# Stacked attention scores with K and Q projected one pipeline step ahead

## The edit

K and Q get a pipeline stage of their own (`p`), one step before attention, so that there are 68 steps instead of 67. K is projected in slot 0 into `b_pt` and Q in slot 1 into `b_ct`. Both, hi and lo, are written to DRAM and read back as stacked operands: for a pair of heads, `q_st` has on its partitions the 32 rows of Q hi, Q hi and Q lo, and `k_st` the block diagonals of K hi, K lo and K hi, with zeros in the last 32 partitions. One matmul of 256 columns then gives two heads with all three terms. The mask is added after the two matmuls of a quad. Small operands (`rsm`, `rT`, `pick`, `lT`, `wparts`, `wT`, `sel`) are padded with zeros to 128 rows or columns. Two of the eight copies of transposed probabilities go from VectorE to ScalarE, `hb` gets a second buffer, and several operations move to other slots.

```diff
+TERMS = ((0, 0), (0, 1), (1, 0))
...
-        pick_r = sb("pick_r", [HEADS, KT, P], F32R)
-        sel_b = sb("sel_b", [PARTS * E, E, P], BF16)
+        pick_r = sb("pick_r", [P, KT, P], F32R)
+        sel_b = sb("sel_b", [P, E, P], BF16)
...
+            def step(e, p, a, f, c, odd):
+                if p is not None:
+                    if later(p):
+                        sp.wait_ge(st_ready, at(p - 1, STACK, STACK))
+                    sp.wait_ge(k_ready, at(p, KT, KT))
+                    sp.dma_start(k_rows.rearrange("c t p n -> p (c t) n"),
+                                 kT.rearrange("p c t n -> p (c t) n")).then_inc(k_out, 16)
+                    sp.wait_ge(q_ready, at(p, KT, KT))
+                    sp.dma_start(q_rows.rearrange("c t p n -> p (c t) n"), ...).then_inc(q_out, 16)
...
-                        sp.dma_start(kbd[DK * j:DK * j + DK, :, :, :, j, :]..., kT[DK * j:DK * j + DK]...)
+                if p is not None:
+                    if later(p):
+                        sp.wait_ge(s_done, at(p - 1, STEPS, STEPS))
+                    sp.wait_ge(k_out, at(p, 16, 16))
+                    for i, (_, part) in enumerate(TERMS):
+                        for b in range(2):
+                            r = 2 * DK * i + DK * b
+                            sp.dma_start(k_st[r:r + DK, :, b, :].bitcast(F32),
+                                         k_rows[part].rearrange("t (u b r) n -> b r (t u) n", b=2, r=DK)[b]).then_inc(st_ready, 16)
+                    sp.wait_ge(q_out, at(p, 16, 16))
+                    for i, (part, _) in enumerate(TERMS):
+                        r = 2 * DK * i
+                        sp.dma_start(q_st[r:r + 2 * DK].bitcast(F32),
+                                     q_rows[part].rearrange("t (u r) n -> r (t u) n", r=2 * DK)).then_inc(st_ready, 16)
...
             def scores(a, q):
                 s, c = divmod(q, QUADS)
                 if q == 0:
-                    pe.wait_ge(q_ready, at(a, KT, KT))
-                    pe.wait_ge(kbd_ready, at(a, KBD, KBD))
+                    pe.wait_ge(st_ready, at(a, STACK, STACK))
                 if q >= 2:
                     pe.wait_ge(exp_done, at(a, 4 * STEPS, 4 * (q - 1)))
-                pe.matmul(b_s[q % 2][:], ident_b[:], mask_b[:].unsqueeze(1).broadcast_to([P, 4, P]), start=True, stop=False)
-                t, heads = c // 2, slice(c % 2 * 4, c % 2 * 4 + 4)
-                m = passes(b_s[q % 2][:], [x[:, t, SEQ * s:SEQ * s + SEQ] for x in qT],
-                           [kbd[:, part, s, t, heads, :]... for part in range(2)], start=False)
+                elif later(a):
+                    pe.wait_ge(exp_done, at(a - 1, 4 * STEPS, 4 * (STEPS - 1 + q)))
+                for i in range(2):
+                    pe.matmul(b_s[q % 2][:, GT * i:GT * i + GT], q_st[:, 2 * c + i, SEQ * s:SEQ * s + SEQ],
+                              k_st[:, 2 * c + i, :, SEQ * s:SEQ * s + SEQ], start=(i == 0), stop=False, skip_group_check=True)
+                pe.matmul(b_s[q % 2][:], ident_b[:], mask_b[:].unsqueeze(1).broadcast_to([P, 4, P]), start=False, stop=True,
+                          skip_group_check=True).then_inc(s_done, 1)
...
                         for s in range(GS):
-                            m = pe.transpose(b_m[:, GT + E * s:GT + E * s + E], lT[:, SEQ * s:SEQ * s + SEQ],
-                                             ident_f[0:E, 0:E])
+                            m = pe.transpose(b_m[:, GT + SEQ * s:GT + SEQ * s + SEQ], lT[:, SEQ * s:SEQ * s + SEQ],
+                                             ident_f[:])
...
-                    if e is not None:
-                        if t == 9:
-                            pe.wait_ge(zT_ready, at(e, 1, 1))
-                            project(1, b_s[1]).then_inc(k_done, 1)
...
-                    if e is not None and t == 9:
-                        project(0, b_s[0]).then_inc(q_done, 1)
+                        if t == 9:
+                            spread(g, 0)
...
+                    if p is not None and t == 0:
+                        pe.wait_ge(zT_ready, at(p, 1, 1))
+                        project(1, b_pt).then_inc(k_done, 1)
+                    if p is not None and t == 1:
+                        if f is not None:
+                            pe.wait_ge(vs_ready, at(f, 1, 1))
+                        project(0, b_ct).then_inc(q_done, 1)
+                    if e is not None and t == 12:
+                        pe.wait_ge(z_ready, at(e, GS, GS))
+                        pose(z, b_pt).then_inc(z_posed, 1)
```

More of the change, by code:

```diff
@@ L40 @@
 TOP_K = 6
+PAIRS = HEADS // 2
+TERMS = ((0, 0), (0, 1), (1, 0))
 FS = 256
@@ L68, in later, with beyond @@
     return not (isinstance(g, int) and g == 0)
+def beyond(g, n):
+    return not (isinstance(g, int) and g < n)
 def build(nc, ids, table, base_pe, gamma, beta, wq, bq, wk, bk, wv, bv, wo, bo,
@@ L153, in build @@
         rs1, rs2, rs3 = (sb(n, [P, GS]) for n in ("rs1", "rs2", "rs3"))
-        zT, qT = pair("zT", [P, KT, GT]), pair("qT", [P, KT, GT])
-        kT = early_view(2, GS, KT, SEQ)
-        kbd = sb("kbd", [P, 2, GS, KT, HT, SEQ], F32R)
+        zT = pair("zT", [P, KT, GT])
+        qT = sb("qT", [P, 2, KT, GT], F32R)
+        kT = early_view(2, KT, GT)
+        q_st = sb("q_st", [P, PAIRS, GT], F32R)
+        k_st = sb("k_st", [P, PAIRS, 2, GT], F32R)
+        q_rows = nc.dram_tensor("q_rows", (2, KT, P, GT), F32, kind="Internal").ap()
+        k_rows = nc.dram_tensor("k_rows", (2, KT, P, GT), F32, kind="Internal").ap()
         v_s = late_view(GS, D)
@@ L162, in build @@
         nm = sb("nm", [P, STEPS, 4])
-        sm, rsm = sb("sm", [P, GS, HEADS]), sb("rsm", [P, GS, HEADS])
+        sm, rsm = sb("sm", [P, GS, HEADS]), sb("rsm", [P, GS, P])
         pr = early_view(PRS, 4, SEQ)
         pT = [early_view(4, SEQ), early_view(4, SEQ), late_view(4, SEQ)]
-        rT = pair("rT", [HEADS, GT])
+        rT = pair("rT", [P, GT])
         cu = early_view(GS, KT * SEQ)
@@ L228, in build @@
         ROUTE = 12
-        KBD = 16 * HT
+        STACK = 16 * 3 * len(TERMS)
         W_LOADS = 16 * 28
         def bodies(step, eng):
[L235 to L244, removed]
+            step(0, None, None, None, None, 1)
+            step(1, 0, None, None, None, 0)
+            step(2, 1, 0, None, None, 1)
+            step(3, 2, 1, 0, None, 0)
+            for p in range(3, groups - 2):
+                step(p + 1, p, p - 1, p - 2, p - 3, p % 2)
+            step(groups - 1, groups - 2, groups - 3, groups - 4, groups - 5, groups % 2)
+            step(None, groups - 1, groups - 2, groups - 3, groups - 4, (groups - 1) % 2)
+            step(None, None, groups - 1, groups - 2, groups - 3, groups % 2)
+            step(None, None, None, groups - 1, groups - 2, (groups - 1) % 2)
+            step(None, None, None, None, groups - 1, groups % 2)
         def has_next(e):
@@ L257, in ffn_steps, with keep_pT @@
                     yield f, n
+        def keep_pT(copy, eng, a, q):
+            eng.wait_ge(p_posed, at(a, STEPS, q + 1))
+            if q >= PTS:
+                eng.wait_ge(pv_done, at(a, OCTS, (q - PTS) // 2 + 1))
+            elif later(a):
+                eng.wait_ge(pv_done, at(a - 1, OCTS, OCTS))
+            copy(pT[q % PTS].rearrange("p j n -> p (j n)"), b_pt[:]).then_inc(pT_ready, 1)
         block = ctx.enter_context(nc.Block())
@@ L276, in _ @@
                 load_chunk(c, c % RING)
-            def step(e, a, f, c):
+            def step(e, p, a, f, c, odd):
[6 more added lines that the diff above has]
+                    sp.wait_ge(q_ready, at(p, KT, KT))
+                    sp.dma_start(q_rows.rearrange("c t p n -> p (c t) n"),
+                                 qT[:].bitcast(F32).rearrange("p c t n -> p (c t) n")).then_inc(q_out, 16)
                 if c is not None:
@@ L346, in scale_h, with residual @@
                     pool.tensor_tensor(h[:], h[:], beta_s[:].unsqueeze(1).broadcast_to([P, GS, D]), ALU.add).then_inc(h_ready, 1)
[L348 removed]
+            def residual(g, odd):
                 pool.wait_ge(h_ready, at(g, 1, 1))
[L351 to L353 removed]
+                if beyond(g, 2):
+                    pool.wait_ge(h1_ready, at(g - 2, 1, 1))
+                pool.tensor_tensor(hb[odd], h[:], bo_s[:].unsqueeze(1).broadcast_to([P, GS, D]), ALU.add).then_inc(hb_ready, 1)
             def weigh(f, u):
@@ L374, in step @@
                             weigh(g, n)
-                    if t == 1 and has_next(e):
+                    if t == 2 and has_next(e):
                         gather(e + 1)
@@ L378, in step @@
                         rstd(f, mean3, GS, mv3, ve3, rs3, var3, rstd3, 1, slice(0, GS))
-                    if a is not None and t == 3:
-                        residual(a)
+                    if p is not None and t == 3:
+                        residual(p, odd)
                     if e is not None:
@@ L456, in high_part, with squash, step @@
```

(126 more changed lines are left out.)

200 lines of the change are left out of this document (77 added, 123 removed).

## The computation

```python
h = layernorm(dequantised_table[ids] + base_pe) * gamma + beta
z = _layernorm(h)
q, k, v = z @ Wq.T + bq, z @ Wk.T + bk, z @ Wv.T + bv      # 16 heads of 16
scores = einsum('bqhd,bkhd->bhqk', q, k) / 4
scores = where((j <= i) & (j >= i - 128), scores, -10000.0)
attn = softmax(scores) + 1e-9
h = h + (attn @ v).reshape(B, S, 256) @ Wo.T + bo
z2 = _layernorm(h)
w = top 6 of softmax(z2 @ router_w)
h = h + sum_e w_e * ((silu(z2 @ w_gate_e) * (z2 @ w_up_e)) @ w_down_e)   # 8 experts, width 128
      + shared expert of width 256 (two units of 128)
```

## Where the time went without the edit

| | before |
|---|---|
| time, median of 3 runs | 3303.26 us (3301.93 to 3304.97) |
| profiled execution: its time / span of its profile | 3306.04 us / 3304.2 us |
| granted TensorE clock, mean | 0.995 of full |
| busy share of the span: PE, PEld | 91%, 80% |
| busy share: DVE, ACT, POOL | 77%, 54%, 44% |
| share of the chain that ended last on PE | 89% |

### Its profile

The page is one execution under the profiler, slowest core; times in us unless marked ns, Lnnn a source line. Parts: engine busy times, 40 slices in busy tenths (PEclk is TensorE's granted clock), DMA queues, the critical chain, the costliest instruction groups (busy, mean ns, idle before and its releaser), DMA issues.

```text
span 3304.2 us, 72843 instructions
## 1 busy us (share of the span) xinstructions
PE 2998.6 (91%) x25346; PEld 2630.9 (80%) x25346; DVE 2553.4 (77%) x5949; ACT 1790.9 (54%) x6982; POOL 1458.5 (44%) x1938
## 2 busy tenths in 40 slices
PE   0008999999999999999999999999999999999998
PEld 0006888888888888888888888888888888888887
DVE  8986777777777777777777777777777777777774
ACT  1004565566555655565556555655565555555653
POOL 3002444445444544454445444444444444444543
PEclk9999999999999999999999999999999999999998
DMA  8741011101110111011111111111101110111010
GB/s 301 238 162 27 21 24 24 27 21 24 24 27 21 24 26 25 21 23 27 24 23 22 27 24 24 20 27 24 25 19 27 24 26 18 27 24 26 19 20 11
DMA packets 115567, 129.16 MB, mean 39 GB/s; under 512 B 13404, under 2 KB 103660, under 8 KB 115204
## 3 DMA queue, kind: packets, MB, share of 16 engines
q1 hardware_dynamic: 99488, 101.84, 13.7%
q0 software_dynamic: 6144, 16.79, 1.8%
q10 hardware_dynamic: 9572, 5.91, 0.7%
HBM read 74.15 MB, written 16.78 MB: 28 GB/s over the span
## 4 chain that ended last, share of the span: by engine, by line
PE 89%; ACT 1%; DVE 1%; issue 1%; POOL 0%; SPq 0%; DMA 0%; POOLq 0%; DVEq 0%
PE b_g L845 11%; PE b_g L847 9%; PE b_g L846 9%; PE b_pt L878 7%; PE b_s L846 5%; PE b_s L845 5%; PE b_s L847 5%; PE b_y L845 5%; PE b_y L846 5%; PE b_y L847 4%; PE b_ct L894 4%; PE b_s L864 4%; PE b_m L1014 3%; PE b_m L845 2%; PE b_ct L995 1%; PE b_m L846 1%
## 5 line engine op out<-in xcount | busy, mean ns | idle before, releaser
L443 ACT ACTIVATE early<-b_s,nm 128x128 f32<-128x128 f32 x2048 | 725.5, 367 | 344.1 <-DVE nm L635 335.7
L365 POOL TENSOR_TENSOR hh_lo<-late,hh_hi 128x256 fp32r<-128x256 f32 x640 | 475.2, 742 | 692.4 <-ACT hh_hi L456 688.8
L845 PE MATMUL b_g<-z2T_hi,gu_w_hi 128*128 128x256 f32 x2560 | 770.7, 301 | 0.0
L847 PE MATMUL b_g<-z2T_hi,gu_w_lo 128*128 128x256 f32 x2560 | 715.1, 279 | 0.0
L846 PE MATMUL b_g<-z2T_lo,gu_w_hi 128*128 128x256 f32 x2560 | 713.1, 279 | 0.0
L361 POOL TENSOR_TENSOR late<-late 128x256 f32<-128x256 f32 x512 | 398.8, 779 | 627.0 <-issue 358.5
L679 DVE SCALAR_TENSOR_TENSOR late<-late,b_g 128x256 f32<-128x256 f32 x640 | 266.0, 416 | 418.1 <-ACT late L531 410.8
L845 PEld LDWEIGHTS b_g<-z2T_hi,gu_w_hi 128*128 128x128 f32 x2560 | 483.2, 189 | 75.7 <-issue 54.7
L846 PEld LDWEIGHTS b_g<-z2T_lo,gu_w_hi 128*128 128x128 f32 x2560 | 483.8, 189 | 0.0
L847 PEld LDWEIGHTS b_g<-z2T_hi,gu_w_lo 128*128 128x128 f32 x2560 | 481.8, 188 | 0.0
L443 ACT ACTIVATION_READ_ACCUMULATOR early<-b_s,nm 128x1 f32 x2048 | 416.4, 203 | 0.0
(11 more groups left out here) (152 smaller groups left out, 7178.9 us busy)
## 6 DMA issues: line engine op xcount, KB each, us to landing
early<-in_table SPq DMA_DIRECT2D x58, 866.5 KB, 4.4
kbd<-early SPq DMA_DIRECT2D x512, 64.0 KB, 2.5
out<-late SPq DMA_DIRECT2D x64, 256.0 KB, 2.1
late<-in_table,gi POOLq DMA_INDIRECT x128, 2.9
late<-in_down ACTq DMA_DIRECT2D x1, 1024.0 KB
late<-in_gate ACTq DMA_DIRECT2D x2, 512.0 KB
late<-in_up ACTq DMA_DIRECT2D x2, 512.0 KB
late<-in_wq ACTq DMA_DIRECT2D x1, 256.0 KB
```

The lines of the kernel that those rows point to most:

```text
L365: pool.tensor_tensor(hh[1][:, u % HBUF, :], hw[:, u % 2, :], hh[0][:, u % HBUF, :].bitcast(F32), ALU.subtract).then_inc(h_lo, 1)
L443: act.activation(pr[:, q % PRS, j, :], b_s[q % 2][:, SEQ * j:SEQ * j + SEQ], ACT.Exp, bias=nm[:, q, j:j + 1], accum_out=sm[:, s, hd:hd + 1 ...
L845: pe.matmul(dst, lhs[0], rhs[0], start=start, stop=False, **kw)
L847: return pe.matmul(dst, lhs[1], rhs[0], start=False, stop=stop, **kw)
```

## Expected

The prediction took TensorE to bound the steady part: 3303 us, less 323 saved, plus 7 for transposes, 10 for the extra pipeline step and 95 of returned waiting, about 3090, leaning to 3075 us, between 2990 and 3165.

## Measured

New time over old: 1.0224, so slower.

The changed kernel took 3377.10 us, median of 4 runs (3376.04 to 3378.56), against 3302.65 us (3301.93 to 3304.97) for the kernel before: the ratio is 1.0224, 95% interval 1.0207 to 1.0242. It is slower by 74 us. The profiled execution took 3378.56 us, its span is 3376.8 us, the granted clock 0.994.

A forecast was written before the change was run, and what follows sets the result against it.

The forecast's parts named there:

- TensorE bounds the kernel in its steady part: Steady part: TensorE busy 495.35 of 500 us, so its removed time shortens the kernel until another engine's chain takes over.
- The sizes of TensorE's savings: Score quads from 0.92 to 0.47 us, plus padding of few-row operands at 1.45 us; together 5 us a group, 323 us.
- the padded pair: Matmul pair with the 24-row operand, padded to 128 rows: the next matmul should take 0.12 us instead of 0.31.
- I estimate that 1.5 us a group returns as TensorE waiting, about 95 us.: Saved TensorE time given back as waits, for VectorE's load, uncovered routing between slots 8 and 9, and full ScalarE.
- the other terms: 323 us saved on TensorE; added, larger router transposes at 0.1 us a group (7 us) and the extra pipeline step, 10 us.
- the 5 us of the removed steps: TensorE time forecast to go in each group: 3.6 us from the score quads and 1.45 us from padding.
- the exponentials fill ScalarE in slots 0 to 7: Slots 0 to 7: ScalarE is filled by exponentials, one ground for the 1.5 us a group returning as TensorE waiting.
- The K and Q projections no longer cover the routing chain between slots 8 and 9.: Between slots 8 and 9 routing loses its cover; part of the 1.5 us a group of TensorE waiting, not sized alone.
- K and Q go through DRAM ... about 3380 us.: Strongest way to slower: stacked reads landing 6 us or more into the next group delay every group; slower had 0.06.

## Looking back

### Why the prediction was wrong

It forecast 3075 us (2990 to 3165), faster with a chance of 0.92; the kernel took 3377.1 us against 3302.65 us before.

**The cause.** The measured loss of 74 us comes from the order of four operations on VectorE and GpSimd, which the change moved along with the matmuls ("several operations move to other slots"), and which the prediction put at nothing, without a reason. Three of them (first normalisation, low part of Q, statistics of the second normalisation) came to stand on VectorE between a slot's gating products and the next quad's maximum, where each step pays for them with 1.07, 0.78 and 1.0 us; before, two of them ran while VectorE waited for ScalarE, and the low part of Q behind the last quad. The fourth, GpSimd's gather, came to stand ahead of the reciprocal root that the third normalisation on VectorE waits for (a wait of 1.19 us once the other three were put back). With these three put ahead of their slot's gating products and the gather put back into slot 1, the changed kernel took 3238.3 us: 139 us less, and 2.0% faster than the kernel before. The three VectorE operations alone, put back so, gave 3300.6 us: they make the whole loss, and with the gather put back too, what is left of the change is a gain of 64 us. The converse holds too: two of the VectorE moves and the gather's, made alone in the kernel before, cost 209 us (there the late statistics also kept TensorE waiting, 100.5 us in all instead of 18.4).

**"TensorE bounds the kernel in its steady part ... So TensorE time that goes, goes from the end, until another engine's chain takes over."** This is the step that failed: in the slots with scores another chain takes over almost at once. The step rested on a busy share of 99%, and the chain, 89% TensorE, seemed to say the same. But beside TensorE's work in these slots runs a loop nearly as long. From VectorE's maximum of one quad of heads it goes over ScalarE's four exponentials, its copy and tanh to VectorE's two gating products, and to the maximum of the next quad, 3.63 us in each of the first three. ScalarE's part of it in the kernel before, in slot 1, by its timeline (the exponentials begin at 1513.28):

```profile
1513.28 0.37 ACT L443 ACTIVATE early<-b_s,nm 128x128 f32<-128x128 f32 x1 [1.54 <-DVE nm L635]
...
1514.67 0.43 ACT L456 ACTIVATE hh_hi<-late 128x256 fp32r<-128x256 f32 x1
1514.98 0.40 ACT L531 ACTIVATE late<-b_g 128x256 f32<-128x256 f32 x1
```

With VectorE's maximum at 1512.57, its gating products from 1515.40 and its next maximum at 1516.20, that is 3.63 us in which nothing waits for a matmul. With two of three score passes left out of the kernel before, 236 us of matmuls, the time fell by 48 us, and these three distances stayed (3.62 to 3.75 us). Of 3.2 us of matmuls that went in a step between the first and the eighth maximum, 0.3 us came out of the time. The Trainium skill says of the busy share, in "Trainium Kernel Development and Optimization", section Performance Expectations, that matmul busy time is a bad measure of how close a kernel is to the limit, because matmuls are pipelined. The traces agree that the measure misleads: busy 495 of 500 us before, and four fifths of the matmul time taken away bought nothing. The reason that they show is the loop, and not the pipelining.

**The sizes of TensorE's savings** were right: a quad fell from 0.92 to 0.46 us (0.47 forecast), and the matmul behind the padded pair steps in 0.11 us instead of 0.31 (0.12 forecast).

**"I estimate that 1.5 us a group returns as TensorE waiting, about 95 us."** This is the term that was mis-sized, and it had no loop in it. With the four operations put back and the other terms taken as they stand (3303 - 323 + 7 + 10), 241 us are missing to the 3238.3 measured: 3.8 us a group came back instead of 1.5. It came back in two places. Between the first and the eighth maximum of a step, the projections of K and Q (about 2.8 us) took the place of most of the 3.2 us of score matmuls that went, and the loop did not get shorter: 25.95 us, against 25.47 before. Slots 8 to 12 lost the projections and the first quad's 0.46 us, and became 1.54 us shorter; TensorE now waits there for the routing weights and for V. How the 3.8 us divide between the two is not settled by a run. In the changed kernel as it was, TensorE's busy time fell from 46.6 to 43.2 us a step (busy share times step), and the step grew from 47.0 to 48.15: it waits about 5 us in each. (That busy time fell by 3.4 us, and not by the 5 us of the removed steps, isn't settled; a busy matmul is shown with 0.28 us where its step is 0.12, so every gap leaves a longer end in it.) The prediction noted that the exponentials fill ScalarE in slots 0 to 7 and that VectorE has 35 of 42 us of work, but drew no path through the two. It also counted only what moved between engines, not where a moved operation stands in its engine's order. "PSUM — Partial Sum Buffer" of the Trainium skill, section Engine vs sequencer instructions, states that the queues of ScalarE, VectorE and GpSimd are strictly first in, first out. The trace agrees: in slot 1 the third quad's scores are done at 1508.39 and its maximum starts at 1508.83, when the normalisation ahead of it is through.

**"The K and Q projections no longer cover the routing chain between slots 8 and 9."** Right: TensorE's wait for the routing weights grew from 3.8 to 74.9 us in all, 1.2 us a group. That is most of the 1.5 us that the prediction set for all waits together.

**"K and Q go through DRAM ... about 3380 us."** The time is hit to 0.1% by luck, and the mechanism is wrong. The reads land about 4 us before they are needed, TensorE waited for them once, 2.6 us in the whole run, and with one third of them the kernel took 3372.95 us.

**Still open.** In the repaired order a step is 45.97 us. Slots 8 to 12 hold 20.0 us of it; over that whole run TensorE waits 75.3 us for the routing weights and 54.2 us for V. And the Q projection, which stands ahead of the third quad's scores, makes that quad's maximum 0.65 us later than in the kernel before. Nothing was tried against either.

### What to carry to other kernels

A chain of waits shows one path; a second loop of nearly the same length (here 0.3 us less in the 25.5 us between the first and the eighth maximum) stays invisible until the first is shortened. Before pricing work that goes from a full engine, follow one repeated operation of each other engine from one instance to the next, and see whether the removed instruction is on that path at all. When operations move in an in-order queue, price each by the wait that it falls into: ahead of a blocked instruction it is free up to the length of that wait; behind it, on a loop without slack, the whole of it is paid (here 1.07 us for the first normalisation), though VectorE was busy for only 373 of 500 us.

### What the runs showed of the hardware

A normalisation pair on VectorE (two operations of 128x256) took 0.72 to 0.74 us with GpSimd idle, 1.15 us (at 1507.76 in the changed kernel) beside a GpSimd product of 128x256, and 2.0 us when it ran together with GpSimd's 128x512 addition. VectorE's 2.0 us, and then GpSimd's product and addition, in the changed kernel:

```profile
1517.81 2.04 DVE L660 TENSOR_SCALAR late<-late,mv,rs 128x256 f32<-128x256 f32 x2 [0.41 <-POOL rs L376]
```

```profile
1507.93 0.83 POOL L403 TENSOR_TENSOR late<-late 128x256 f32<-128x256 f32 x1 [0.45 <-DVE late L738]
...
1517.68 1.28 POOL L395 TENSOR_TENSOR hb_odd<-late,bo_s 128x512 f32<-128x512 f32 x1
```

"SBUF — State Buffer" of the Trainium skill, section Who interferes with whom, says that the port pair shared by the two is an exclusive lock rather than shared bandwidth. The durations agree with that (the pair took 1.3 us longer beside an addition of 1.28 us), though no run here separates a lock from shared bandwidth. This normalisation, the third, stands between the fifth and the sixth maximum in both kernels, so its 2 us are part of that distance (4.17 and 4.41 us).
